# Fp32 sums on four column tiles, a layer-1 weight applied early, and six leaky parts per stretch on VectorE

### Which function is being tuned?

```python
# layer 0: attention of every item over its neighbours, then elu, residual, layernorm
scores = ((x @ W) @ a1)[:, None] + ((ent @ W) @ a2)[None, :]
e = where(scores > 0, scores, 0.2 * scores)
attention = softmax(where(adj > 0, e, -9e15), axis=1)
x1 = layernorm(x + elu(attention @ ent + x))
# layer 1: mean over the neighbours, one weight of 128x64 for [mean, x1], residual, layernorm
mean = (adj == 1) @ x1 / deg
out = layernorm(x1 + concatenate([mean, x1], axis=1) @ weight + bias)
```

### What does the change do?

The fp32 sums of a tile were two matmuls of 64 output rows by 512 items and four of 32 rows by 256 items; they become twelve of 32 rows by 256 items, four column tiles side by side. In each stretch of blocks 1 to 7, six tiles get their leaky part from VectorE, 22 pairs behind its sweep. The product with layer 1's weight moves before the aggregation: in layer 0 each block's x1 is transposed and multiplied with both halves of the weight, the first product is what is stored in halves for layer 1, and the second is added to x1 with the bias and stored as the residual. Layer 1's transposes, ScalarE copies and weight products go.

```diff
-LEAD = 21
+LEAD = 22
-TURN_BEST, TURN_PARTS, TAKE_ROWS = (6, 18), (4, 21), (3, 21)
+BY_VECTOR = (3, 8, 14, 20, 26, 31)
+TURN_BEST, TURN_PARTS, TAKE_ROWS = (6, 20), (4, 23), (3, 24)
 def by_vector(g):
-    return False
+    return g in VECTOR
+VECTOR = {first_pair(u) * PAIR + t for u in range(U) if UNITS[u][0] for t in BY_VECTOR}
...
+            def copy_x1T(b):
+                dve.wait_ge(x1_T, b + 1)
+                V.tensor_copy(x1T, turn_x).then_inc(x1T_in, 1)
...
+            def split_yz(b):
+                dve.wait_ge(yz_ps, b + 1)
+                V.tensor_copy(pairs(x16[:, :, 0:F]), yz[:, :, :, 0:F]).then_inc(split_step, 1)
+                V.tensor_tensor(pairs(ya[:]), pairs(ya[:]), yz[:, :, :, F:2 * F], ALU.add).then_inc(split_step, 1)
...
             for r in range(BP):
+                if r < LEAD:
+                    relus_behind(TOTAL + r)
                 v, k = divmod(r, GROUP)
                 dve.wait_ge(score_in, (TOTAL - RING + r // 2 + 1) * PAIR)
                 dve.wait_ge(again_ld[r % ESLOTS], r // ESLOTS * 16 + 16)
...
                 if r == 12:
-                    split_x1(last - 1)
-                if r == 24:
+                    take_x1(last - 1)
+                if r == 14:
                     evac(U - 2)
+                if r == 20:
+                    copy_x1T(last - 1)
+                if r == 25:
+                    split_yz(last - 1)
...
             add_elu(last)
-            split_x1(last)
+            take_x1(last)
+            copy_x1T(last)
+            split_yz(last)
...
+            def turn_x1(b):
+                pe.wait_ge(x1_in, b + 1)
+                flat = ya[:, :, :].rearrange("p t f -> p (t f)")
+                for n in range(HT):
+                    ins = nc.tensor.transpose(turn_x[:, n * P:(n + 1) * P], flat[:, n * P:(n + 1) * P], ident[:, :])
+                ins.then_inc(x1_T, 1)
...
+            def weigh_x1(b):
+                pe.wait_ge(x1T_in, b + 1)
...
+                for t in range(IT):
+                    n, h = divmod(t, 2)
+                    ins = M(yz[:, n, h, :], x1T[h * F:(h + 1) * F, n * P:(n + 1) * P], wt_s[h * F:(h + 1) * F, :],
+                            start=True, stop=True)
+                ins.then_inc(yz_ps, 1)
...
                 pr = prob[0:J, g % PROBS, :]
-                for h in range(2):
-                    M(ps[h * F:(h + 1) * F, 4, :], ent[0:J, jt, :], pr[:, h * HALF:(h + 1) * HALF],
-                      start=fresh, stop=True, skip_group_check=True)
-                for r in range(4):
-                    ins = M(ps[r * COL:(r + 1) * COL, 5, 0:QUART], ones[0:J, 0:COL],
-                            pr[:, r * QUART:(r + 1) * QUART], start=fresh, stop=True, skip_group_check=True)
+                for k in range(3):
+                    side = ent[0:J, jt, k * COL:(k + 1) * COL] if k < 2 else ones[0:J, 0:COL]
+                    for r in range(4):
+                        ins = M(ps[r * COL:(r + 1) * COL, 4 + k // 2, k % 2 * QUART:(k % 2 + 1) * QUART], side,
+                                pr[:, r * QUART:(r + 1) * QUART], start=fresh and k != 1, stop=True,
+                                skip_group_check=True)
...
+                    if closes(u) and UNITS[u][0] >= 1:
+                        if t == 24:
+                            if u + 1 < U:
+                                pe.wait_ge(rowst_in, u + 2)
+                            else:
+                                pe.wait_ge(evac_step, 2 * (U - 1))
+                            turn_x1(UNITS[u][0] - 1)
+                        if t == 28:
+                            weigh_x1(UNITS[u][0] - 1)
...
-            edges_of(0, 0, {}, True)
+            edges_of(0, 0, {5: lambda: turn_x1(BLOCKS - 1), 6: lambda: weigh_x1(BLOCKS - 1)}, True)
             with pe.Fori(0, BLOCKS // 2 - 1) as two:
-                edges_of(two * 2 + 1, 1, behind(two * 2))
-                edges_of(two * 2 + 2, 0, behind(two * 2 + 1))
-            edges_of(BLOCKS - 1, 1, behind(BLOCKS - 2))
-            turn_nx(BLOCKS - 1)
-            apply_weight(BLOCKS - 1)
+                edges_of(two * 2 + 1, 1, {})
+                edges_of(two * 2 + 2, 0, {})
+            edges_of(BLOCKS - 1, 1, {})
```

More of the change, by code:

```diff
@@ L55 @@
 EPS = 1e-5
-VEC_EVERY = 6
 UNITS = [(0, k0, k1) for k0, k1 in ((0, 5), (5, 12), (12, 21), (21, BP))]
@@ L155, in gnn_program @@
         x16 = sb("x16", [P, IT, XW], F16)
-        wt_s = sb("wt_s", [P, F], F32)
+        wt_s = sb("wt_s", [P, 2 * F], F32)
         bias_s = sb("bias_s", [P, F], F32)
@@ L167, in gnn_program @@
         agg = ent[:, 0:19, :].rearrange("p a b -> p (a b)")[:, 0:9 * XU].rearrange("p (t w) -> p t w", t=9)
-        nx = prob[:, 0, :].rearrange("p (t w) -> p t w", t=IT)
-        nxT = prob[:, 1, :]
+        x1T = yb[:, :, :].rearrange("p t f -> p (t f)")
         ps = ctx.enter_context(nc.psum_tensor("ps", [P, 8, HALF], F32))
@@ L176, in gnn_program @@
         turn_s = ps[0:IT, 6, 0:P]
-        turn_f = turn[:, HT:2 * HT, :].rearrange("p t (h f) -> p h t f", h=2)
+        yz = ps[:, 6:8, :].rearrange("p h (n w) -> p n h w", w=P)
+        turn_x = ps[:, 7, :]
+        turn_q = ps[:, 7, :].rearrange("p (r q k c) -> p q k r c", r=4, q=2, k=2)
+        turn_f = ps[:, 7, :].rearrange("p (t f) -> p t f", f=F)
         turn_d = turn[:, 0:2, :].rearrange("p q (r w) -> p r q w", r=4)[:, :, :, 0]
@@ L241, in gnn_program @@
         agg_free = sem("agg_free")
[L242 to L247, removed]
+        x1_in = sem("x1_in")
+        x1_T = sem("x1_T")
+        x1T_in = sem("x1T_in")
+        yz_ps = sem("yz_ps")
+        yz_read = sem("yz_read")
+        z_ld = sem("z_ld")
         fin_step = sem("fin_step")
@@ L263, in feat @@
         def feat(acc):
-            return acc[:, :, 0:F].rearrange("p (h t) f -> p h t f", h=2)
+            return acc[:, :, 0:F]
         def dens(acc):
@@ L307, in _ @@
             load_xs(1)
-            sp.dma_start(wt_s[:], wt1).then_inc(ld_1, 16)
+            for h in range(2):
+                sp.dma_start(wt_s[h * F:(h + 1) * F, :].rearrange("f (k o) -> f k o", k=2),
+                             wt1.rearrange("(k f) o -> f k o", k=2)).then_inc(ld_1, 16)
             sp.dma_start(bias_s[:], bias1.to_broadcast([P, F])).then_inc(ld_1, 16)
@@ L333, in _ @@
                 if opens(u) and b >= 2:
-                    store_x1(b - 2)
+                    sp.wait_ge(x1_in, b - 1)
                     load_x(b - 1)
@@ L337, in _ @@
                     load_xs(b + 1)
+                if closes(u) and b >= 2:
+                    store_x1(b - 2)
                 if closes(u) and b >= 1 and b + 1 < BLOCKS:
@@ L340, in _ @@
                     load_s(b + 1)
+            sp.wait_ge(x1_in, BLOCKS - 1)
+            load_x(BLOCKS - 1)
             store_x1(BLOCKS - 2)
-            load_x(BLOCKS - 1)
             sp.wait_ge(x2_clear, 1)
@@ L641, in add_elu, with take_x1, pairs @@
                 assert at[0] == EPI
-            def split_x1(b):
+            def take_x1(b):
                 dve.wait_ge(var_out, b + 1)
-                V.tensor_tensor(ya[:], ya[:], over_f(mom[:, 7, :]), ALU.mult).then_inc(split_step, 1)
-                dve.wait_ge(split_step, b * 3 + 1)
-                V.tensor_copy(x16[:, :, 0:F], ya[:]).then_inc(split_step, 1)
+                V.tensor_tensor(ya[:], ya[:], over_f(mom[:, 7, :]), ALU.mult).then_inc(x1_in, 1)
+            def copy_x1T(b):
+                dve.wait_ge(x1_T, b + 1)
+                V.tensor_copy(x1T, turn_x).then_inc(x1T_in, 1)
+            def pairs(ap):
+                return ap.rearrange("p (n h) f -> p n h f", h=2)
+            def split_yz(b):
+                dve.wait_ge(yz_ps, b + 1)
+                V.tensor_copy(pairs(x16[:, :, 0:F]), yz[:, :, :, 0:F]).then_inc(split_step, 1)
+                V.tensor_tensor(pairs(ya[:]), pairs(ya[:]), yz[:, :, :, F:2 * F], ALU.add).then_inc(split_step, 1)
                 dve.wait_ge(split_step, b * 3 + 2)
-                V.tensor_tensor(yb[:], ya[:], x16[:, :, 0:F], ALU.subtract).then_inc(split_step, 1)
+                V.tensor_tensor(pairs(yb[:]), yz[:, :, :, 0:F], pairs(x16[:, :, 0:F]), ALU.subtract).then_inc(split_step, 1)
                 dve.wait_ge(split_step, b * 3 + 3)
-                V.tensor_scalar(x16[:, :, F:2 * F], yb[:], LO, None, ALU.mult).then_inc(x16_in, 1)
+                V.tensor_scalar(x16[:, :, F:2 * F], yb[:], LO, None, ALU.mult).then_inc(yz_read, 1)
+                if b == 0:
+                    dve.wait_ge(ld_1, 48)
+                V.tensor_tensor(ya[:], ya[:], over_t(bias_s[:]), ALU.add).then_inc(x16_in, 1)
             for u in range(U):
@@ L657, in _ @@
                 for k in range(n):
-                    if opens(u) and b >= 2 and k == 8:
+                    if opens(u) and b >= 2 and k == 6:
                         item_logits(b)
@@ L667, in _ @@
                         if k == 6:
-                            split_x1(b - 2)
+                            take_x1(b - 2)
+                    if closes(u) and b >= 2:
```

(34 more changed lines are left out.)

### What did one profiled run look like?

The page is one execution under the profiler, slowest core; times in us unless marked ns, Lnnn a source line. Parts: engine busy times, 40 slices in busy tenths (PEclk is TensorE's granted clock), DMA queues, the critical chain, the costliest instruction groups (busy, mean ns, idle before and its releaser), DMA issues.

```text
span 1591.7 us, 29889 instructions
## 1 busy us (share of the span) xinstructions
PE 1472.6 (93%) x12272; PEld 560.5 (35%) x12272; DVE 989.8 (62%) x1621; ACT 1185.0 (74%) x1153; POOL 349.1 (22%) x593
## 2 busy tenths in 40 slices
PE   6589879999999999999999999999999999988996
PEld 3122112222222222222222222222222259988996
DVE  7766977676776587757776876686663561223223
ACT  0689779989999999999999999999999940000000
POOL 1211332223232222322232222232212210000000
PEclk9799989999999999999999999999999999999997
DMA  7977999999999999999999999999949979978760
GB/s 193 185 132 143 231 175 205 155 205 193 175 167 220 183 168 186 204 197 149 198 188 207 159 206 190 184 166 219 186 79 162 204 144 335 317 233 292 243 223 21
DMA packets 135137, 303.28 MB, mean 191 GB/s; under 512 B 31809, under 2 KB 31873, under 8 KB 134873
## 3 DMA queue, kind: packets, MB, share of 16 engines
q0 software_dynamic: 79824, 219.58, 76.0%
q1 hardware_dynamic: 52873, 77.59, 15.3%
q10 hardware_dynamic: 2304, 4.20, 0.7%
HBM read 386.84 MB, written 66.91 MB: 285 GB/s over the span
## 4 chain that ended last, share of the span: by engine, by line
issue 37%; ACT 23%; PE 21%; DVE 10%; DMA 8%; POOL 1%; SPq 0%; POOLq 0%; ACTq 0%; DVEq 0%
ACT prob L760 19%; PE ps L930 9%; PE ps L933 5%; PE ps L920 5%; DMA edge<-adj_t 5%; DMA off<-rowst 3%; ACT ps L751 2%; DVE best L516 2%; DVE off L501 1%; DVE off L683 1%; POOL mom L373 1%; DMA ent<-ent_t 1%; DVE edge L511 0%; PE ps L891 0%; DVE best L537 0%
## 5 line engine op out<-in xcount | busy, mean ns | idle before, releaser
L760 ACT ACTIVATE prob<-ps,t_lo 125x1024 f32<-125x1024 f32 x528 | 579.1, 1097 | 54.5 <-PE ps L920 54.5
L751 ACT ACTIVATE ps<-s_bc,t_hi 125x1024 f32<-125x1024 f32 x528 | 590.3, 1118 | 15.9
L930 PE MATMUL ps<-prob,ent 125*64 125x512 f32 x2112 | 578.3, 626 | 17.0 <-ACT denT L769 17.0
L501 DVE TENSOR_SCALAR off<-adjb,code 125x1024 bf16<-125x1024 bf16 x528 | 235.6, 488 | 249.8 <-PE ps L920 244.5
L920 PE MATMUL ps<-off,negrow 128*128 128x512 bf16 x1056 | 324.5, 390 | 38.9 <-DMA off<-rowst 33.1
L933 PE MATMUL ps<-prob,ones 125*32 125x256 f32 x4224 | 340.8, 395 | 0.0
L516 DVE TENSOR_TENSOR best<-best,off 125x2048 bf16<-125x2048 bf16 x264 | 321.5, 1218 | 1.1
L398 POOL DMA_DIRECT2D edges<-edge x214 | 120.3, 562 | 662.1 <-DVE edge L511 652.0
L985 PE MATMUL ps<-adjb,off 125*128 125x129 f16 x4224 | 247.8, 222 | 12.0 <-DVE ps L720 10.1
L985 PEld LDWEIGHTS ps<-adjb,off 125*128 125x128 fp8e4 x4224 | 246.3, 99 | 12.6 <-issue 12.5
L933 PEld LDWEIGHTS ps<-prob,ones 125*32 125x32 f32 x4224 | 83.5, 108 | 436.1 <-issue 436.1
(11 more groups left out here) (121 smaller groups left out, 519.0 us busy)
## 6 DMA issues: line engine op xcount, KB each, us to landing
adjb<-adj_t POOLq DMA_DIRECT2D x264, 512.0 KB, 13.3
edges<-edge POOLq DMA_DIRECT2D x231, 256.0 KB, 11.2
off<-edges SPq DMA_DIRECT2D x77, 768.0 KB, 5.5
edge<-adj_t POOLq DMA_DIRECT2D x33, 512.0 KB, 9.1
s_bc<-s_row SPq DMA_DIRECT2D x8, 512.0 KB, 8.5
ent<-ent_t SPq DMA_DIRECT2D x1, 2112.0 KB, 8.8
x_d<-x SPq DMA_DIRECT2D x8, 260.0 KB, 23.4
xs<-x_t SPq DMA_DIRECT2D x8, 256.0 KB, 24.4
```

The source lines that it names most:

```text
L501: V.tensor_scalar(off[0:J, s + n * IB:s + (n + 1) * IB], a[0:J, n * IB:(n + 1) * IB], 0.0, code[0:J, jt:jt + 1], ALU.is_le, ALU.max).then_ ...
L751: A.activation(score[g % 2][0:J], s_bc[0:J, b % 2, :], ACT.Relu, bias=t_hi[0:J, jt:jt + 1]).then_inc(relu_in, 1)
L760: A.activation(prob[0:J, g % PROBS, :], score[g % 2][0:J], ACT.Exp, bias=t_lo[0:J, jt:jt + 1]).then_inc(prob_in, 1)
L930: M(ps[h * F:(h + 1) * F, 4, :], ent[0:J, jt, :], pr[:, h * HALF:(h + 1) * HALF], start=fresh, stop=True, skip_group_check=True)
```

### How long did it take before?

| what | value |
|---|---|
| time, median of 3 runs | 1594.37 us (1592.65 to 1597.17) |
| the profiled execution: its time, its span | 1593.53 us, 1591.7 us |
| busy share of the span | PE 93%, ACT 74%, DVE 62%, POOL 22% |
| leaky part on ACT (L751) | 528 times, mean 1118 ns |
| exponential on ACT (L760) | 528 times, mean 1097 ns |
| busy between 700 and 1000 us (layer 0), of 300 us | PE 290.13, ACT 290.59, DVE 213.93 |
| copy of 128x1161 fp32 from PSUM on DVE (L710) | 8 times, mean 1369 ns |
| edges of the first block made again on DVE (L683) | 33 times, mean 1227 ns |
| load for L683, issue to landing | median 9.1 us, four buffers |
| span of layer 1 in the chain of waits | from 1318.05 us to the end |

### What was expected?

The prediction took ScalarE, with TensorE close behind, to bound layer 0. Minus 45 us for blocks, minus 22 for layer 1 and plus 23 for the seam and last x1 made minus 44: 1550 us, range 1522 to 1583.

### What happened to the run time?

New time over old: 1.007, so slower.

The changed kernel takes 1606.2 us, the median of six runs (1602.24 to 1609.24), against 1594.98 us for the kernel before in the same comparison: the ratio is 1.007, 95% interval 1.0053 to 1.0086. It is slower by 0.7%, where 2.8% faster was forecast. The profiled execution has a span of 1602.8 us, 11.1 us more than the 1591.7 us of before.

What follows compares the result with a forecast made beforehand.

Steps and rivals of the forecast that it cites:

- blocks of 143 us, 6.5 less, times seven, minus 45: Layer 0, blocks 1 to 7: each falls from 149.5 to about 143 us, together 45 us less.
- ScalarE 136 us and TensorE 137 us a block: Layer 0: without 12 leaky parts ScalarE needs about 136 us a block; TensorE with faster sums, turns and x1 products about 137.
- The prices in this step: Layer 0: a tile takes 1.97 us on TensorE, and VectorE pays about 1.2 us for each leaky part.
- the lateness: Layer 0: leaky parts stand in order behind VectorE's bursts, so some come late; blocks about 143 us against TensorE's 137.
- The slower outcome that the forecast did name: Sums on TensorE: each round costs 0.57 us, a tile 2.25, a block about 155, the kernel about 1632; slower overall had 0.13.
- about 19 us later: Seam: twelve of 33 remaking steps, 1.23 us each, and reloads of 9 us per four fall behind layer 0's end.
- The term for the removal: Layer 1: TensorE loses 1.04 and 1.95 us per block, partly overlapped; with about 4 us at the end, minus 22 us.
- the one for the x1: Start of layer 1: the last block's x1, through transposes and products, holds TensorE some 4 us more, within the plus 23.
- ScalarE's two passes as what fills a block: Layer 0: ScalarE's passes of 1.12 and 1.10 us fill a tile's 2.27 us, with TensorE close behind at 2.12.

### Why was the prediction wrong?

**The main cause.** The six leaky parts per stretch that moved to VectorE cost the kernel about 36 us and brought nothing on balance. With them taken out and all else of the change kept, the kernel took 1570.3 us instead of 1606.2, 1.6% faster than the kernel before (ratio 0.9843, interval 0.982 to 0.9866). By parts of the profiled spans, which differ by 34 us, the leaky parts cost 9.9 us in block 1, 14.2 in block 7, 8.5 at the seam (from the last copy of the sums to the first matmul of layer 1) and 0.8 in layer 1, and in blocks 2 to 6 a block takes 148.3 us with them and 148.2 without.

**The step that failed: blocks of 143 us, 6.5 less, times seven, minus 45.** The forecast gave ScalarE 136 us and TensorE 137 us a block, and left some 6 us for leaky parts that come late. Measured were minus 1.9 us in each of blocks 2 to 6, plus 1.1 in block 1 and plus 10.3 in block 7, together plus 1.9. The prices in this step were right: a tile takes 1.97 us on TensorE as forecast, and a leaky part 1.28 us on VectorE against 1.2. What was mis-sized was the lateness. About half of the miss lies in blocks 2 to 6, a third in block 7 and the rest in block 1.

In blocks 2 to 6 ScalarE's relief turned into waiting. In a window of 730 us its work fell from 707.6 to 657.8 us, and its waits for TensorE's masks rose from 8.7 to 62.1 us, because TensorE waited for VectorE. VectorE was busy 72% of the time in these blocks before and 83% after, which looks like room. But its queue is in order: it waits there for exponentials (51.5 us of the 730), for free edge buffers (25.6), for masks to be used (19.8). A leaky part stands behind all that, and TensorE waited 37.4 us of the 730 for VectorE, 7.6 us a block, read from the kernel that differs from the changed one only in its last 22 pairs and whose trace has all records. Taken off 148.3 that leaves 140.7, an estimate, against the 137 that the forecast gave TensorE.

The slower outcome that the forecast did name, 0.57 us for every round of the sums and 2.25 us a tile, did not occur; the lateness had no case of its own.

**Why VectorE was late.** In blocks 2 to 6 its work and its store waits together left no time for the leaky parts, and either one alone filled what the other gave up. A kernel that compares only 64 of 2048 columns for the edges brought a block only from 148.3 to 145.8 us, since waits for stores took up 58.8 of the 67.2 us that it saved. Stores of a sixteenth of the size gave 147.6. Both together gave 141.1, less than the 143 of the forecast, and TensorE's waits for VectorE fell to 14.2 us in 700. These kernels leave work out; how much of it a complete kernel could spare, no run shows. Making the leaky parts one pair earlier gave only 1.1 us, and with both cuts in place the block got 1.5 us longer, so the distance in the queue was not the main cause.

**The waits that the forecast did not see.** At the end of layer 0 VectorE waits 20.2 us for the first load of the remaking of the edges. That wait stood in the kernel before as well, where it cost nothing. Now a leaky part stands behind it, and TensorE stood still for 18.6 us. The forecast had noticed that the remaking and the leaky parts now share a queue, and priced only one direction of it: the remaking held up by the leaky parts, not the leaky parts by the remaking's loads. Giving the leaky parts of the last 22 pairs back to ScalarE brought 1584.1 us, 22 us less, all of it in block 7 and at the seam. Block 1 shows the same in its trace: VectorE waits 6.3 us for GpSimd in the layernorm of block 0, where the kernel before waited 7.3 us, and a leaky part now stands behind it and keeps TensorE for 8.0 us.

**The seam.** Layer 1 was forecast to start about 19 us later, since twelve of the 33 remaking steps would fall behind the last leaky part. The seam grew by 20.1 us, from 3.3 to 23.4, and twelve steps did fall behind. But without the leaky parts the seam is still 14.8 us, so they account for 8.5 of the 20.1: the mechanism was half of it, and that the size came out right is partly luck. With the column tiles alone it is 5.7 us, so 2.4 us come with the faster sums and most of the rest with the early weight, whose copy of x1 holds the remaking for 4.9 us.

**Layer 1.** Forecast were minus 22 us, and about 4 us back for the last block's x1. Layer 1 got 9.5 us shorter. A period of 32.4 us became 29.8, five times, which is 13; at the two borders of the loop only 1.6 us came together (39.6 and 38.9 became 38.7 and 38.3); and from the last aggregation to the end 5.6 us were saved: about 20.5. Against that TensorE waited 6.65 us for the last block's x1 to be stored and loaded, took 1.8 us for its transposes and products, and then ran slowly for a while, at a granted clock of 0.50 (46 matmuls in the first 5 us, where 92 ran in 5 us at 1.00), which cost about 3 us. The term for the removal was about right; the one for the x1 was 4 us where about 11 were measured.

**A gain that the forecast did not claim.** It took ScalarE's two passes as what fills a block, and gave faster sums alone no gain. The column tiles alone, put into the kernel before, gave 1583.8 us (ratio 0.9944, interval 0.9925 to 0.9962), with blocks of 148.5 us instead of 150.2 while ScalarE's work was unchanged. In the window of 730 us ScalarE was busy for 707.6 us before and 715.6 us then, and its waits for TensorE fell from 12.6 to 4.5 us: shorter sums keep the fuller engine waiting less, even where they do not set the pace.

The Trainium skill says in Perfetto Trace Analysis, Identifying the Most-Contended Engine, that matmul busy time says little of how close TensorE is to its limit. This case agrees: between 400 and 1130 us of the kernel before, TensorE's records covered 706.7 of 730 us, 97%; with the column tiles and the early weight, but no leaky part on VectorE, they still covered 678.5, 93%, although a tile's work takes 1.97 us from start to start and a tile had 2.25 us. The same section takes occupancy as a fair measure for VectorE; here 83% was already too much for leaky parts in time, because the waits inside its queue came on top.

### What carries over to other kernels?

Work that is moved to an engine with idle time enters that engine's queue, and it inherits every wait that stands ahead of it; list those waits first, above all the loads at a change of phase that so far held up nobody. Judge the room by busy time plus the waits that the engine can't give up, in the stretch between two results that another engine needs. When taking one suspected cost away changes little, look whether another wait grew by the same amount, and take both away before the cost is acquitted.

### What did the runs show of the hardware?

Twenty-four passes of 256 columns on four column tiles (two for each of the twelve fp32 matmuls) took 1.43 us from start to next start, where four passes of 512 columns on two halves and eight of 256 on four quarters had taken 1.58 for the same products. That is 0.48 us for each of three rounds of four quarters, where the single round of before took 0.57 by itself: rounds that follow one another are cheaper. The Trainium skill (TensorE: Matmul & The Clock Gate, Measured speedup vs the span model) gives a pack of tiles the time of one matmul and about 4 ns for every further tile; the shorter time here agrees in kind, and no run here measured one tile by itself.

TensorE's granted clock had a mean of 0.71 of full speed between 1280 and 1320 us of the changed kernel, with the 17 us wait at the seam in it, and 0.99 in the 300 us from 400 on: part of that stretch ran at 1.2 GHz and not at 2.4. From 1300 to 1317 us TensorE was busy for 0.60 of 17 us, at 0.50. From 1322 to 1327 us, back at 1.00, it ran 92 matmuls of layer 1; after the wait for the last block's x1, from 1352 to 1357 us, it ran 46 of the same matmuls at 0.50.
